# A vision-transformer kernel: part of the patch stage's squares, and a third fold of their sums, on GpSimd

### What is the reference?

```python
x = _ln(patches, ln_p1_g, ln_p1_b) @ W_patch + b_patch     # LayerNorm over the 3072 values of a patch
x = _ln(x, ln_p2_g, ln_p2_b)
x = concat([cls, x]) + pos                                 # 17 tokens of 64
for i in range(4):                                         # 4 layers of attention and MLP
    x = x + attention(_ln(x, ...)) @ Wo[i] + bo[i]
    x = x + gelu(_ln(x, ...) @ W1[i] + b1[i]) @ W2[i] + b2[i]
h = _ln(x, ln_f_g, ln_f_b)
h = _layernorm(h + attn(h)); h = _layernorm(h + ffn(h))    # one more attention, one gated FFN
```

### What was edited?

GpSimd squares the last 512 of the 3072 columns of each piece, with a multiplication, and ScalarE the first 2560. VectorE's two folds stay, but its first also waits for GpSimd's squares. Then GpSimd adds columns 512 to 767 onto columns 0 to 255 (`third_fold`), and TensorE, which now waits for that fold, has four matmuls for the sums of a piece, not six. GpSimd clears `hp` in four parts between its squares. GpSimd's order is: squares of piece q, third fold of piece q-1. The loads also wait for GpSimd's squares.

```diff
@@ -163,6 +163,8 @@
             return t[r, c * CC:(c + 1) * CC].rearrange("p (m t) -> p m t", t=TOK)
 
 
+        BY_POOL = PIECE - 4 * PC
+
         def ps_patch(c):
             return ps[:, c % 2, 0:PC]
 
@@ -289,6 +291,7 @@
             for q in range(RING, PIECES):
                 sp.wait_ge(s["patch_mm"], q - RING + 1)
                 sp.wait_ge(s["squares"], q - RING + 1)
+                sp.wait_ge(s["other_squares"], q - RING + 1)
                 load(q)
             sp.dma_start(pk4[:, :], a["pk4"]).then_inc(s["fin_in"], 16)
             final_sp(sp)
@@ -302,7 +305,8 @@
                 act.wait_ge(s[f"x_in{q % RING}"], 16 * (q // RING + 1))
                 if q >= 2:
                     act.wait_ge(s["p_sum"], q - 1)
-                act.activation(sqp[:, q % 2, :], xin[:, q % RING, :, :].rearrange("p k n -> p (k n)"), ACT.Square).then_inc(s["squares"], 1)
+                act.activation(sqp[:, q % 2, 0:BY_POOL], xin[:, q % RING, :, :].rearrange("p k n -> p (k n)")[:, 0:BY_POOL],
+                               ACT.Square).then_inc(s["squares"], 1)
 
             def fused_weights(k):
                 l = k % DEPTH
@@ -554,16 +558,16 @@
 
             def square_sums(q):
                 c, h2 = divmod(q, 2)
-                pe.wait_ge(s["fold2"], q + 1)
+                pe.wait_ge(s["fold3"], q + 1)
                 if h2 == 0 and c >= 2:
                     pe.wait_ge(s["p_var"], c - 1)
                 if q == 0:
                     pe.wait_ge(s["pk2_in"], 16)
-                for j in range(3):
+                for j in range(2):
                     for f in range(2):
                         w = (2 * j + f) * PC
                         mm = pe.matmul(ps_sq(c)[64 * f:64 * f + 64, :], sum_sq_w, sqp[:, q % 2, w:w + PC],
-                                       start=(h2 == 0 and j == 0), stop=(h2 == 1 and j == 2))
+                                       start=(h2 == 0 and j == 0), stop=(h2 == 1 and j == 1))
                 mm.then_inc(s["p_sum"], 1)
 
             def tokens(c):
@@ -1039,6 +1043,7 @@
             def fold(q):
                 v = sqp[:, q % 2, :]
                 dve.wait_ge(s["squares"], q + 1)
+                dve.wait_ge(s["other_squares"], q + 1)
                 dve.tensor_tensor(v[:, 0:PIECE // 2], v[:, 0:PIECE // 2], v[:, PIECE // 2:PIECE], ALU.add).then_inc(s["fold1"], 1)
                 dve.wait_ge(s["fold1"], q + 1)
                 dve.tensor_tensor(v[:, 0:PIECE // 4], v[:, 0:PIECE // 4], v[:, PIECE // 4:PIECE // 2], ALU.add).then_inc(s["fold2"], 1)
@@ -1136,7 +1141,7 @@
                 dve.tensor_tensor(wide(nrm, w), wide(x, w), wide(rstd, w), ALU.mult).then_inc(s["nrm"], 1)
                 dve.wait_ge(s["nrm"], p + 1)
                 if p == 0:
-                    dve.wait_ge(s["pads"], 1)
+                    dve.wait_ge(s["pads"], 4)
                 dve.tensor_scalar(hp[:, 2 * w * CP:2 * (w + 1) * CP, 0:TOK], wide(nrm, w).rearrange("p (m t) -> p m t", t=TOK),
                                   lay[:, GA, l:l + 1], lay[:, BA, l:l + 1], ALU.mult, ALU.add).then_inc(s["h"], 1)
                 if p % 2 == 0:
@@ -1326,8 +1331,28 @@
         def _(pool):
             for zero in (vo_all[:, :, :], w1s[:, :, :, :]):
                 pool.memset(zero, 0.0).then_inc(s["w_zero"], 1)
-            pool.wait_ge(s["w_sums"], 1)
-            pool.memset(hp[:, :, :], 0.0).then_inc(s["pads"], 1)
+
+            def other_squares(q):
+                pool.wait_ge(s[f"x_in{q % RING}"], 16 * (q // RING + 1))
+                if q >= 2:
+                    pool.wait_ge(s["p_sum"], q - 1)
+                v = xin[:, q % RING, :, :].rearrange("p k n -> p (k n)")[:, BY_POOL:PIECE]
+                pool.tensor_tensor(sqp[:, q % 2, BY_POOL:PIECE], v, v, ALU.mult).then_inc(s["other_squares"], 1)
+
+            def third_fold(q):
+                v = sqp[:, q % 2, :]
+                pool.wait_ge(s["fold2"], q + 1)
+                pool.tensor_tensor(v[:, 0:2 * PC], v[:, 0:2 * PC], v[:, 4 * PC:6 * PC], ALU.add).then_inc(s["fold3"], 1)
+
+            for q in range(PIECES + 1):
+                if q < PIECES:
+                    other_squares(q)
+                if q:
+                    third_fold(q - 1)
+                if 4 <= q < 8:
+                    pool.wait_ge(s["w_sums"], 1)
+                    pool.memset(hp[:, (q - 4) * NPAIR // 4:(q - 3) * NPAIR // 4, :], 0.0).then_inc(s["pads"], 1)
+
             def swapped(p):
                 m = slice(2 * (p % NW) * CP, 2 * (p % NW + 1) * CP)
                 pool.wait_ge(s["h"], p + 1)
@@ -1335,12 +1360,12 @@
                     pool.tensor_copy(hs[64 * f:64 * f + 64, m, :], hp[64 - 64 * f:128 - 64 * f, m, 0:TOK]).then_inc(s["hs_pool"], 1)
                     pool.wait_ge(s["hs_pool"], swapped_by_pool(p) - p % 2 + f)
 
-            pool.wait_ge(s["pads"], 1)
+            pool.wait_ge(s["pads"], 4)
             for p in range(NW):
                 swapped(p)
             pool.wait_ge(s["ff"], NCH)
             pool.memset(pn[:, :, TOK:32], 0.0).then_inc(s["pads"], 1)
-            pool.wait_ge(s["pads"], 2)
+            pool.wait_ge(s["pads"], 5)
             for k in range(FINAL + 1):
                 for lag in (6, 7):
                     if round_of(k, lag) is not None:
```

### What does the profiler show before the change?

How to read it: one execution, slowest core, us unless ns; L and a number is a source line. 1 busy time by engine, 2 the same in 40 slices (tenths; PEclk the granted TensorE clock), 3 DMA queues, 4 the chain that set the end, 5 groups by cost and what they waited for, 6 DMA issues and landing times.

```text
span 344.6 us, 12123 instructions
## 1 busy us (share of the span) xinstructions
PE 289.9 (84%) x5288; PEld 212.3 (62%) x5288; DVE 208.3 (60%) x488; ACT 226.9 (66%) x431; POOL 71.3 (21%) x131
## 2 busy tenths in 40 slices
PE   3899999999568998988889888898887888865794
PEld 3899988998445665655556555564655655643451
DVE  3755976677555575747667475675845367632235
ACT  2538879989544467595766867667685586732485
POOL 3020000000024223314333233432314133220000
PEclk9999999999955899999999999999999699976698
DMA  7999999850000000000000000000000000000001
GB/s 301 430 427 430 431 425 359 292 239 2 0 0 4 2 2 4 4 2 2 5 2 4 2 2 4 3 2 3 4 2 2 2 2 4 3 2 2 1 2 65
DMA packets 3971, 29.90 MB, mean 87 GB/s; under 512 B 720, under 2 KB 1232, under 8 KB 1744
## 3 DMA queue, kind: packets, MB, share of 16 engines
q1 hardware_dynamic: 3920, 29.14, 20.8%
HBM read 28.57 MB, written 0.56 MB: 85 GB/s over the span
## 4 chain that ended last, share of the span: by engine, by line
PE 35%; DVE 25%; ACT 25%; POOL 6%; issue 5%; DMA 2%; SPq 0%; POOLq 0%; ACTq 0%
ACT sqp L305 6%; PE ps L550 4%; DVE pt L1157 3%; PE ps L688 3%; POOL pn L1357 3%; ACT arena L409 3%; ACT L414 3%; DMA hp<-in_pk 2%; PE ps L760 2%; DVE hp L1140 2%; DVE sqp L1042 2%; PE ps L703 2%; ACT arena L404 2%; DVE x L1168 2%; DVE arena L1177 2%
## 5 line engine op out<-in xcount | busy, mean ns | idle before, releaser
L305 ACT ACTIVATE sqp<-arena 128x3072 f32<-128x3072 f32 x16 | 44.2, 2760 | 14.4 <-DMA arena<-in_x 14.3
L550 PE MATMUL ps<-arena,wp 128*64 128x128 f32 x768 | 47.4, 281 | 1.6 <-DMA arena<-in_x 1.6
L550 PEld LDWEIGHTS ps<-arena,wp 128*64 128x64 f32 x768 | 43.3, 141 | 3.0 <-DVE wp L1033 1.5
L718 PE MATMUL ps<-arena,vo_all 128*128 128x136 f32 x256 | 39.3, 299 | 4.4 <-ACT arena L398 4.1
L718 PEld LDWEIGHTS ps<-arena,vo_all 128*128 128x128 f32 x256 | 33.3, 197 | 11.8 <-ACT arena L398 11.8
L1042 DVE TENSOR_TENSOR sqp<-sqp 128x1536 f32<-128x1536 f32 x16 | 28.1, 1756 | 15.4 <-ACT sqp L305 15.2
L404 ACT ACTIVATE arena<-arena 128x272 f32<-128x272 f32 x32 | 13.7, 429 | 34.2 <-DVE arena L1177 34.1
L1157 DVE STREAM_TRANSPOSE pt<-pn 128x512 f32<-128x512 f32 x32 | 22.6, 707 | 14.9 <-POOL pn L1357 14.9
L688 PE MATMUL ps<-hp,mu_all 64*64 64x136 f32 x256 | 28.8, 314 | 2.4 <-POOL hs L1335 2.4
L1357 POOL TENSOR_TENSOR pn<-arena,ri 128x272 f32<-128x272 f32 x32 | 21.2, 662 | 43.4 <-DVE ri L1152 43.4
L691 PE MATMUL ps<-hs,mu_all 64*64 64x136 f32 x256 | 28.7, 315 | 0.0
(11 more groups left out here) (185 smaller groups left out, 608.6 us busy)
## 6 DMA issues: line engine op xcount, KB each, us to landing
arena<-in_x SPq DMA_DIRECT2D x16, 1536.0 KB, 10.6
pt<-in_pk SPq DMA_DIRECT2D x1, 1280.0 KB, 15.0
pk<-in_pk SPq DMA_DIRECT2D x1, 642.0 KB, 7.5
pk<-in_pk SPq DMA_DIRECT2D x1, 606.0 KB, 7.9
out<-arena SPq DMA_DIRECT2D x4, 136.0 KB, 1.7
hp<-in_pk SPq DMA_DIRECT2D x1, 408.0 KB, 3.2
hp<-in_pk SPq DMA_DIRECT2D x1, 384.0 KB, 8.4
wimg<-x SPq DMA_DIRECT2D x2, 4.2 KB, 1.9
```

The lines of the kernel that those rows point to most:

```text
L305: act.activation(sqp[:, q % 2, :], xin[:, q % RING, :, :].rearrange("p k n -> p (k n)"), ACT.Square).then_inc(s["squares"], 1)
L550: mm = pe.matmul(ps_patch(c)[64 * f:64 * f + 64, :], wp[:, HALF * h2 + j, :], xin[:, q % RING, j, f * PC:(f + 1) * PC], start=(h2 == 0 and ...
L718: mm = pe.matmul(ps_o, vo_all[:, l, hd * 128:hd * 128 + 128], G[:, c, :, :, :].rearrange("p (i h) a t -> p i h (a t)", h=HEADS)[:, :, hd, ...
```

### How fast was the old version?

| what | value |
|---|---|
| time, median of 3 runs | 347.01 us |
| profiled execution, its own time | 346.36 us |
| its span | 344.6 us |
| busy: PE, DVE, ACT, POOL | 289.9, 208.3, 226.9, 71.3 us |
| ACT, squares of a piece (L305) | 16 of 2760 ns |
| DVE, first fold (L1042) | 16 of 1756 ns |
| busy in 60 to 80 us: PE, DVE, ACT, POOL | 19.89, 14.81, 18.51, 0.00 us |
| DMA in 60 to 80 us: busy share, rate | 0.62, 236 GB/s |
| DMA in 20 to 40 us: busy share, rate | 1.01, 426 GB/s |
| granted TensorE clock in 60 to 80, 80 to 100, 100 to 120 us | 1.00, 0.84, 0.65 |

### Faster or slower?

The kernel now needs 1.9% more time.

| | before | after |
|---|---|---|
| median of 4 runs each | 347.26 us | 357.34 us |
| ratio, with its 95% interval | | 1.0187 [1.0146, 1.0228] |
| profiled execution, its span | 344.6 us | 351.4 us |
| DVE busy / ACT busy / POOL busy | 208.3 / 226.9 / 71.3 us | 221.9 / 220.4 / 107.8 us |

The kernel is slower, by 1.9%, some 6.5 us; the interval of 1.5 to 2.3% leaves open whether it is over 2%. Some executions are slower by some per cent, at a lower granted clock, and the ratios leave such executions out while the medians hold them, so the ratios are the numbers to go by (the two that are left after the change took 353.15 and 353.87 us).

The account below looks back on a forecast made before the run. No single engine was taken to set the patch stage's pace: ScalarE, TensorE and the way between them alternate. That way changed by +0.07 us; with gains elsewhere, the sum was about -1.2 us of 347, giving 345.9 us, range 343.0 to 349.0.

Parts of the forecast that it names:

- GpSimd's square of 512 columns runs beside it: Patch stage, beside ScalarE's square: GpSimd's square estimated at 1.2 us, less than the 2.3 us left to ScalarE.
- the third fold and its hop: Between VectorE's folds and TensorE: about 0.75 us added, against 0.46 us saved on ScalarE and 0.22 us on TensorE.
- the savings where one engine is the limit: Some six TensorE-bound slots gain 1.3 us; from 36 to 57 us, where ScalarE or VectorE limits, about 0.7 us together.
- The way to the other side: GpSimd slower beside VectorE: third fold 1.5 us, 0.8 us more per pair of pieces; with half clock could reach 355 us.

### Why was the prediction wrong?

**The main cause of the measured outcome.** The change was 1.9% slower because GpSimd's two operations and VectorE's two-input operations take turns instead of running side by side, and VectorE's folds stand on the way that sets the pace: they went from 1.76 and 0.96 us to 1.92 and 1.27 us on average. A kernel that differs from the one before only by such a load on GpSimd, which no engine waits for, was slower by 2.5% (ratio 1.0254 [1.0192, 1.0317]). With all waits and savings of the change, but GpSimd's operations cut to 16 columns, it was faster by 0.7% (0.9930 [0.9886, 0.9975]). The product of the two is 1.018, and the change measured 1.0187; with intervals of about half a per cent either way, so close an agreement is partly luck. When GpSimd only writes, for about as long and at the same places, the ratio is 1.0005 [0.9969, 1.0041].

**What failed: "GpSimd's square of 512 columns runs beside it".** The prediction took GpSimd's square to run beside ScalarE's at no cost to anyone. It took VectorE's folds at 1.77 and 0.97 us, as before, and the term for what GpSimd does to them was nothing. Under the change they averaged 1.92 and 1.27 us, and a 128-column multiplication with two inputs in SBUF went from 0.29 to 0.74 us. Nothing in those instructions had changed. Nor does the square run only beside ScalarE's: it is released by the sums of the piece two ahead of its own, in the piece at 85 us 1.75 us earlier than ScalarE takes up the same piece, and then VectorE is folding. The question asked was only whether GpSimd would be done in time; it should have been what VectorE does meanwhile. GpSimd's time was estimated at 1.2 us for the squares, and it is 1.04 us when VectorE is quiet, but 1.53 us on average and up to 2.43.

The Trainium skill has the rule, in its page SBUF — State Buffer, section "Who interferes with whom": a VectorE instruction with two SBUF inputs contends with a GpSimd instruction that reads SBUF, and not with one that only writes it. The trace agrees, with a second fold of 1191 ns on average beside reads and 958 ns beside memsets. The Trainium skill's page SBUF — State Buffer, section "SBUF: two separate sides", says that the one that starts first gets the shared ports for its whole instruction and the other fully blocks. By that rule a 16-column operation of GpSimd that comes during a fold waits for the fold's end; it took 1.43 us instead of 0.21 and ended 0.06 us behind the fold, so the trace agrees. For long operations it agrees up to some 0.15 us: a square of 1.04 us ended 0.89 us behind the fold that it waited for, and the second fold of 0.96 us ended 0.82 us behind that square.

**What held: the third fold and its hop.** They were put at about 0.75 us against savings of 0.46 us on ScalarE and 0.22 us on TensorE, even on balance. The third fold took 0.75 us on average, ScalarE's square fell by 0.43 us, and for the last piece, where GpSimd has no further square to make, the way from the square to the sums grew only from 6.47 to 6.62 us. For the piece two ahead of it, with a square of GpSimd in between, that way grew from 6.46 to 7.35 us.

**Not measured by itself: the savings where one engine is the limit.** They were put at 1.2 us net. The kernel with 16 columns on GpSimd gained 0.7%, about 2.4 us. That one also saves the length of the third fold, so it gained more than the change had to give; 1.2 us fits under it, but no run shows that figure.

**The way to the other side that the prediction named was the right direction with the wrong victim.** It had a third fold of 1.5 us beside VectorE, 0.8 us more for each pair of pieces, and with more of the half clock a time of up to 355 us. The third fold kept its 0.75 us; it was GpSimd's square and VectorE's own folds that grew. That the time came out near (353.15 us) is luck as far as that mechanism goes.

**The clock.** From 70.5 to 76.5 us TensorE's granted clock was 0.50, its 1.2 GHz level, where it was at 1.00, its 2.4 GHz level, at that place before the change. 48 instructions of products took 5.32 us instead of 2.77, and eight small ones 1.58 instead of 0.98, together 3.2 us. Before that stretch TensorE had been busy for 16.1 of the 20 us from 40 to 60, against 19.2 in the kernel before. The kernel with GpSimd's load and nobody waiting had 16.2 us there and low stretches as well. With GpSimd's squares alone, the third fold alone, 16 columns, or memsets, TensorE was busy for 17.9, 17.4, 19.1 and 19.2 us there, and there was no low stretch between 20 and 77 us. That reads as a consequence of the lost time, which made the loss larger, and not as a cause of its own; no run forced it. Nor do the times follow the mean granted clock of the profiled executions: 0.934 with the change and 353.15 us, 0.933 before it and 346.36, 0.918 with 16 columns and 346.48. How much was given back in the layers, where the kernel before has a low stretch at 267 to 275 us, was only argued.

Three things stay open. The square and the products of the second piece waited for a load that landed 1.3 us later after the change (ScalarE started on it at 15.51 us against 14.21), and the half clock from 15 to 19 us came behind that wait. The kernel with 16 columns had both (15.82 us), in an execution that was the slowest of its ten (346.48 us, the fastest was 341.45), so they may be worth a part of the loss in this profile. They do not carry the result: the kernel with GpSimd's load and nobody waiting had neither (14.12 us), and lost 2.5%. Why the load landed later wasn't tried. Next, whether the parts add up is not settled to the half per cent: squares alone cost 0.6% and the third fold alone 1.6% with an interval of 0.5 to 2.7%, which leaves room for 1.9%. And that it is the reading in particular which collides, and not the computing, is the rule of the Trainium skill above; the memsets of these runs do neither.

### What carries over to other kernels?

Before giving work that reads SBUF to an idle GpSimd, look at what VectorE does at that time: if its operations have two inputs in SBUF and stand on the way that sets the pace, GpSimd's work is paid for in VectorE's time, as the folds show here (0.96 us became 1.27 on average). An engine's idle share says nothing on this. A load on the helper engine that no one waits for, and then the same waits with next to no load, tell the collision from the latency in two runs.

### What did the runs show of the hardware that was not expected?

- A fold of 768 columns on VectorE takes 0.96 us alone and 1.68 us when GpSimd's square of 512 columns has come during the fold before it; the profile counts the standing still as duration, not as idle time.
- An addition of 16 columns on GpSimd takes 0.22 us, of 256 columns 0.73 us, and a square of 512 columns 1.04 us, where they do not wait for VectorE.
- Sixteen memsets of 1024 columns and sixteen of 768, 27 us of GpSimd in all, cost the kernel nothing that could be measured (ratio 1.0005), while 34 us of multiplications and additions, standing still included, cost 2.5%.
